# A long convolution and a mixture of experts: the table of filter taps is written out in full in memory, and the second pass loads longer pieces of it

## The chip, the cores and the metric

The kernel runs on one core of a Trainium2 chip. The metric is device time in microseconds (us), the median of several executions. The core has TensorE (PE, matrix products), VectorE (DVE), ScalarE (ACT), GpSimd (POOL) and SyncE (SP, which computes nothing and issues DMAs here). SP, ACT and POOL each have a DMA queue of their own, and all queues share 16 DMA engines.

## The reference

Two layers with residual connections over x of shape 8 x 4096 x 512, all in float32. The first is a long convolution along the sequence whose 4096 taps per channel come from 16 decaying exponentials; it is written with an FFT, but any causal convolution with these taps will do. The second is a mixture of 8 low-rank experts, whose outputs are only added to the first 4096 of the 32768 tokens.

```python
def _L0_attn_ref(x, delta, alpha, beta, gamma, omega):
    residual = x * omega
    p, a = sigmoid(delta), sigmoid(alpha)
    q = 1.0 - p * a
    kernel = p * beta * exp(t[None, None, :] * log(q))
    k = einsum('dnl,dn->dl', kernel, gamma * scale)
    out = irfft(rfft(xt, n=2*l) * rfft(k, n=2*l), n=2*l)[..., :l]
    return swapaxes(out, -1, -2) + residual

x = x + _L0_attn_ref(_layernorm(x), ...)
...
for e in range(E):
    mask = (bin_ids == e)
    h = gelu(xr @ w1A[e].T @ w1B[e])
    out = out + mask * (h @ w2A[e].T @ w2B[e])
y = zeros((T, hs)).at[tok].add(flat_w[order] * out)
x = x + y
```

## The kernel before

The sequence is cut into chunks of 128 steps. Inside a chunk the convolution is a product with a 128 x 128 Toeplitz matrix per channel (PE, L1470); what comes from earlier chunks goes through a state of 16 values per channel (L1457, L1272, L1482). The batch is done in two halves, the **first pass** (g = 0) and the **second pass** (g = 1). Each pass has four x tiles of 128 channels; a tile has eight blocks, and each block 16 channels in two units. A unit is centred by POOL and DVE (L582, L1234), scaled by DVE (L1245), multiplied by PE, and added back into x by DVE (L1256).

The Toeplitz matrices are made in SBUF from taps. `taps_d` in memory holds for each of 32 blocks 8 pairs of channels, and per pair 128 taps and 32 zeros, each as two values, one per channel. Row p of the matrix is the same run of taps shifted by p places. `load_weights` on SP (L727 to L739) therefore loads a block's first 32 rows with overlapping reads: 32 partitions, for each 8 runs of 256 values (1 KB), each partition starting two values later (L736). ACT then turns the order and copies the rows to all 128 partitions (L975, L976, L982). Four such blocks fit into `wide`, so a load waits until ACT has used the block four back (`s_rev`), and the decay load behind it (L739) until POOL has (`s_wd`). After each `load_weights` SP issues some of the tile's stores and x loads (L697, L795, L680), in order and on one queue; the next tile starts when all 16 pieces of its x have landed (`s_x`).

Between the passes stands the **expert loop**: 39 tiles of 256 slots, over 427 us. In each, POOL gathers tokens by index (L614) and adds results into the output by index (L549), ACT loads rows of x for the second pass (L1042), DVE takes the statistics of the tokens two tiles ahead (L1302, L1305) and copies the product of rank 64 for PE (L1316, L1318), and PE does the products (L1565 up, L1580 down). SP loads the next tile's weights when PE is done with the buffer (`up_load`, L827) and, in 16 tiles at the loop's start, stores one piece of the last x tile of the first pass (`store_last`, L832). The first four of these go out together, the other twelve one by one in a loop over `j` from 4 to 15.

Of the kernel before, what the change touches and what calls it, by code (L numbers as in the profile page):

```python
# [14 lines left out]
F32 = mybir.dt.float32  # L15
# [5 lines left out]
P = 128  # L21
# [6 lines left out]
def wait(eng, sem, value):  # L28

    if isinstance(value, int) and value <= 0:  # L30
        return
    eng.wait_ge(sem, value)


def now(eng, *values):

    for v in values:
        if not isinstance(v, int):
            eng.compute_val(v)
# [9 lines left out]
def build(nc, x, delta, alpha, beta, gamma, omega, ew, ei, w1a, w1b, w2a, w2b, out, ei_experts=8):  # L49
# [11 lines left out]
    NK = D // KD  # L61
    SB = KD // 2
# [11 lines left out]
    PIECES = 16  # L74
    PR = P // PIECES
    YP = CH // PR
    assert YP % 2 == 0
    LAG = 3 * PIECES // 8
    ZR = P // 4
    assert UC == 8 and NH == 2 and HB * NH == B and NL % LBUF == 0  # L80

    E = ei_experts
# [28 lines left out]
    with ctx:  # L111
# [3 lines left out]
        def sem(name):  # L115
            return ctx.enter_context(nc.semaphore(name))


        taps_d = nc.dram_tensor("taps_d", [NK, SB, P + ZR, 2], F32).ap()
        decay_d = nc.dram_tensor("decay_d", [NK, P, N, KD], F32).ap()  # L120

        y_d = nc.dram_tensor("y_d", [T + 1, D], F32).ap()
# [34 lines left out]
        par = cen_row[0:NU, 0:8 * P].rearrange("p (a b) -> p a b", a=8)  # L157
        zero = xn_row[:, D + 2 * NQ * E:D + 2 * NQ * E + 4 * ZR].rearrange("p (a z) -> p a z", a=2)

        o = D + 2 * NQ * E + 4 * ZR  # L160
        slot_init = xn_row[0:NSC, o:o + 2 * P].rearrange("c (p w) -> c p w", w=2)
# [28 lines left out]
        taps_in = wide[:].rearrange("p (s m) -> p s m", s=SB)  # L190
# [77 lines left out]
        s_w = [sem(f"s_wk{k}") for k in range(WB)]  # L268
# [15 lines left out]
        s_wl1 = sem("s_wl1")  # L284
        s_outb = sem("s_outb")
        s_copy = sem("s_copy")

        s_idx = sem("s_idx")
        s_rt = sem("s_rt")
# [81 lines left out]
        def expert(eng, q):  # L371

            at = q if isinstance(q, int) else eng.snap(q)
            return eng.value_load(t_e[0:1, bass.ds(at, 1)], min_val=0, max_val=E - 1)
# [21 lines left out]
        def _(pool):  # L396
# [74 lines left out]
            def clear(h):  # L471

                pool.memset(wb[:, h, :, :, 0:2 * ZR], 0.0).then_inc(s_wz, 1)

# [42 lines left out]
            for n in range(NL):  # L517
                keep(n)
                if n == LBUF - 1:
                    pool.memset(wb[:, 0, :, :, 0:2 * ZR], 0.0).then_inc(s_late, 1)  # L520
                    pool.memset(near[:], 0.0).then_inc(s_late, 1)
# [146 lines left out]
        def _(sp):  # L668
            def piece(g, t, j, per=PR):

                v = ((t + g) % 2) * P + j * per, g * P + j * per, (t % DG) * P
                return [a if isinstance(a, int) else sp.snap(a) for a in v]
# [26 lines left out]
            for k in range(LBUF):  # L699
# [6 lines left out]
            sp.dma_start(slot_d.rearrange("(c p) w -> c p w", p=P), slot_init).then_inc(s_slot0, 16)  # L706
            sp.dma_start(y_d[T:T + 1].rearrange("a (p z) -> (a p) z", z=4 * ZR),
                         zero[0:D // (4 * ZR)].rearrange("p a z -> p (a z)")).then_inc(s_yz, 16)
# [15 lines left out]
            sp.wait_ge(s_dec, 16 * NK)  # L724
            sp.wait_ge(s_tab, 16)

            def load_weights(i, k):  # L727

                kb = i % NK if isinstance(i, int) else sp.snap(i % NK)
                row = taps_d[bass.ds(kb, 1)].rearrange("k s i d -> k (s i d)")  # L730
                dec = decay_d[bass.ds(kb, 1)].rearrange("k s n d -> (k s) (n d)")
                turned, placed = 2 * (i - WB + 1), i - WB + 1
                now(sp, turned, placed)
                wait(sp, s_rev, turned)

                src = bass.AP(row.tensor, row.offset, [[2, ZR], [2 * (P + ZR), SB], [1, 2 * P]])  # L736
                sp.dma_start(taps_in[k * ZR:(k + 1) * ZR], src).then_inc(s_w[k], 16)
                wait(sp, s_wd, placed)
                sp.dma_start(dk[:, k, :], dec).then_inc(s_dk[k], 16)  # L739

# [7 lines left out]
            def tile(g, t, first, final):  # L748
                second = t == g * DG + 1
                for b in range(BT):  # L750
                    if not (first and b == 0) and not (final and b + WB > BT):
                        load_weights(t * BT + b + WB - 1, (b + WB - 1) % WB)
# [49 lines left out]
            def tiles(g):  # L802
                t0 = g * DG
                if g == 0:
                    for k in (2, 3):
                        load_weights(k, k)
                tile(g, t0, True, False)
                for t in range(t0 + 1, t0 + DG - 1):
                    tile(g, t, False, False)
                tile(g, t0 + DG - 1, False, True)  # L810
# [12 lines left out]
            def up_load(q, k):  # L823
                row = sp.snap(expert(sp, q) * RANK)
                wait(sp, s_up, 4 * (q - 1))
                for h in range(2):
                    sp.dma_start(w1bs[h * RANK:(h + 1) * RANK, k, :],  # L827
                                 w1b[bass.ds(row, RANK), h * (FF // 2):(h + 1) * (FF // 2)]).then_inc(s_wu[k], 16)

            def store_last(j):  # L830
                r0, row, d0 = piece(0, DG - 1, j)
                sp.dma_start(o_rows[:, row:row + PR, d0:d0 + P], xb_row[:, r0:r0 + PR, :]).then_inc(s_outb, 16)  # L832
# [18 lines left out]
            for j in range(YP, PIECES):  # L851
                up_load(5 + j - YP, (5 + j) % 2)
                sp.wait_ge(s_outb, 16 * j)
                store_last(j)
            up_load(5 + PIECES - YP, 1)
            with sp.Fori((6 + PIECES - YP) // 2, (NQ - 1) // 2) as p:
                for k in range(2):
# [1 line left out]
            up_load(NQ - 1, 0)  # L859

            sp.wait_ge(s_a, NQ)
            for k in range(WB):
                load_weights(NK + k, k)
            sp.wait_ge(s_dv, 2 * DV_STATS)
# [778 lines left out]
```

## Time and profile before

| | us |
|---|---|
| median of 3 runs | 1131.36 (1130.05 to 1132.75) |
| profiled execution, device time | 1130.1 |
| its span in the trace | 1128.3 |
| first pass, with the set-up before it | 0 to about 390 |
| expert loop | about 400 to 838 |
| second pass | about 842 to 1107 |
| last stores | to 1128 |

A row of the timeline gives the start, the length, the engine, the line of the code, what is written and read, how many instructions are merged, and in square brackets how long the engine stood idle before it and who ended that. "SPq" and "POOLq" are the queues of these engines: their rows say when a DMA was issued and how long the issue took, not how long the transfer lasted. The DMA share is the mean busy share of the 16 DMA engines; it goes over 1 where the records of packets overlap.

### The profile page before, as it was taken

The numbers are of one execution on the slowest core, as the hardware profiler recorded it, in microseconds if no ns is written. First come the engines' busy times: TensorE is split into PE (matmuls) and PEld (weight loads), VectorE is DVE, ScalarE is ACT, GpSimd is POOL, SyncE is SP. The second block draws the span as 40 slices with busy tenths as digits, with TensorE's granted clock in tenths as the row PEclk, the third lists the DMA queues.
The fourth block names the chain that finished last, engine by engine and source line by source line (L and its number), as shares of the span: only waits on it lengthen the run. The fifth ranks groups of instructions, "written<-read, shape, count | busy, mean of one in ns | idle before, by whom it ended". The sixth has DMA issues, their size and how long they took to land. (4 is left out here: it accounts for less than half of the span.)

```text
span 1128.3 us, 32813 instructions
## 1 busy us (share of the span) xinstructions
PE 923.3 (82%) x11452; PEld 747.3 (66%) x11452; DVE 815.3 (72%) x1360; ACT 785.0 (70%) x1151; POOL 604.6 (54%) x674
## 2 busy tenths in 40 slices
PE   1770598888958868999999999999987888886881
PEld 1550476767747756777777777777766777775771
DVE  5877898988869433566676777766656989796891
ACT  2782598989959734565656566565566989897890
POOL 4344786868765134566666666666655323332330
PEclk9995799999989979999999999999998999899896
DMA  7999799999999986999999889899749989999986
GB/s 243 386 401 353 199 259 227 275 233 296 300 282 320 260 226 191 237 264 293 287 264 253 240 228 257 222 245 241 181 103 252 221 208 280 243 303 291 303 193 150
DMA packets 391625, 288.01 MB, mean 255 GB/s; under 512 B 125416, under 2 KB 339080, under 8 KB 391042
## 3 DMA queue, kind: packets, MB, share of 16 engines
q1 hardware_dynamic: 347458, 211.88, 69.2%
q0 software_dynamic: 19520, 36.26, 14.4%
q10 hardware_dynamic: 24576, 38.94, 10.5%
q8 instruction: 43, 0.70, 0.3%
q14 instruction: 28, 0.23, 0.1%
HBM read 197.41 MB, written 100.61 MB: 264 GB/s over the span
## 5 line engine op out<-in xcount | busy, mean ns | idle before, releaser
L1470 PE MATMUL ps<-xn,wb 128*128 128x128 f32 x2048 | 275.2, 290 | 0.0
L1071 ACT ACTIVATE cen<-ps 128x1024 f32<-128x1024 f32 x156 | 155.8, 1024 | 166.6 <-PE ps L1565 164.0
L1470 PEld LDWEIGHTS ps<-xn,wb 128*128 128x128 f32 x2048 | 250.5, 200 | 17.6 <-issue 3.3
L582 POOL TENSOR_TENSOR cen<-xb,mean 128x512 f32<-128x512 f32 x128 | 142.9, 1117 | 216.7 <-DVE state L1272 157.1
L1245 DVE TENSOR_TENSOR xn<-cen,rstd 128x1024 f32<-128x1024 f32 x128 | 174.9, 1366 | 50.8 <-POOL cen L582 40.8
L1457 PE MATMUL ps<-xn,near 128*32 128x128 f32 x2048 | 86.9, 289 | 125.8 <-DVE xn L1245 76.8
L1565 PE MATMUL ps<-carry,wb 64*128 64x256 f32 x1248 | 169.8, 402 | 8.9 <-issue 5.3
L1580 PE MATMUL ps<-cen,xn 128*64 128x128 f32 x2496 | 160.7, 276 | 0.1
L1580 PEld LDWEIGHTS ps<-cen,xn 128*64 128x64 f32 x2496 | 136.3, 137 | 36.7 <-ACT cen L1071 28.4
L1256 DVE TENSOR_TENSOR xb<-xb,ps 128x1024 f32 (+1 forms) x128 | 152.9, 1194 | 10.0 <-PE ps L1482 10.0
L975 ACT ACTIVATE wb<-wide 32x1024 f32<-32x1024 f32 x126 | 144.4, 1146 | 16.8 <-DMA wide<-taps_d 14.2
L1457 PEld LDWEIGHTS ps<-xn,near 128*32 128x32 f32 x2048 | 52.1, 113 | 148.7 <-issue 71.3
L1565 PEld LDWEIGHTS ps<-carry,wb 64*128 64x128 f32 x1248 | 113.5, 189 | 38.5 <-issue 26.9
L1302 DVE BATCH_NORM_STATS2 tstat<-wide 128x6 f32<-128x512 f32 x78 | 53.9, 693 | 106.4 <-DMA wide<-y_d,pick_g 106.3
L976 ACT ACTIVATE wb<-wide 32x768 f32<-32x768 f32 x126 | 114.9, 912 | 1.5
L614 POOL DMA_INDIRECT wide<-y_d,pick_g x78 | 88.1, 1130 | 46.5 <-POOL pick_g L611 34.6
L466 POOL DMA_INDIRECT slot_d<-rowf,posi x64 | 107.1, 1673 | 10.5 <-issue 10.5
L1234 DVE TENSOR_TENSOR cen<-xb,mean 128x512 f32<-128x512 f32 x128 | 90.2, 704 | 11.0 <-DMA xb<-L_attn_x 10.9
L1482 PE MATMUL ps<-state,carry 32*128 32x128 f32 x2048 | 94.3, 299 | 0.0
L1103 DVE BATCH_NORM_STATS2 wb<-xb 128x512 f32 (+1 forms) x128 | 78.4, 679 | 18.7 <-DMA xb<-L_attn_x 18.2
L1482 PEld LDWEIGHTS ps<-state,carry 32*128 32x128 f32 x2048 | 69.7, 187 | 25.3 <-issue 24.4
L956 ACT ACTIVATE shift_s<-ps,coef 128x124 f32<-128x124 f32 x128 | 45.6, 356 | 57.3 <-PE ps L1457 55.7
(173 smaller groups left out, 1261.6 us busy)
## 6 DMA issues: line engine op xcount, KB each, us to landing
xb<-L_attn_x SPq DMA_DIRECT2D x96, 512.0 KB
out<-xb SPq DMA_DIRECT2D x72, 512.0 KB, 6.6
xb<-L_attn_x SPq DMA_DIRECT2D x32, 1024.0 KB, 10.2
xb<-L_attn_x ACTq DMA_DIRECT2D x128, 256.0 KB
out<-xb SPq DMA_DIRECT2D x88, 256.0 KB, 4.5
wb<-L_ffn_w_B SPq DMA_DIRECT2D x78, 256.0 KB
wide<-taps_d SPq DMA_DIRECT2D x62, 256.0 KB, 6.1
dk<-decay_d SPq DMA_DIRECT2D x62, 128.0 KB, 4.9
```

Of the source, the lines that this page charges most:

```text
L466: pool.indirect_dma_start(out=slot_d, out_offset=bass.IndirectOffsetOnAxis(ap=pos_col[:, c:c + 1], axis=0), in_=row_col[:, 2 * c:2 * c + 2 ...
L582: pool.tensor_tensor(cen[:, k, 0:QB // 2].rearrange("p b r d -> p r b d"), unit_view(pool, g, i, k)[:, :, 0:UC // 2] .rearrange("p r (b d) ...
L975: act.activation(dst[0:ZR], src, ACT.Copy)
L976: act.activation(dst[ZR:2 * ZR, :, :, ZR:P], src[:, :, :, 0:P - ZR], ACT.Copy).then_inc(s_rev, 1)
L1071: act.activation(act_h[:, b % 2].rearrange("p f t -> p (f t)"), ps[:, 2 * (b % 2):2 * (b % 2) + 2, :].rearrange("p a t -> p (a t)"), ACT.G ...
L1245: dve.tensor_tensor(xn[:, k].rearrange("p (b d) r -> p b d r", d=2), cen[:, k].rearrange("p b r d -> p b d r"), rstd[:, g * P:(g + 1) * P] ...
L1256: dve.tensor_tensor(view, view, ps[:, QB * k:QB * k + QB, 0:2 * P] .rearrange("p b (d r) -> p r b d", d=2), ALU.add).then_inc(s_ev, 1)
L1457: ins = pe.matmul(ps[b * 2 * N:(b + 1) * 2 * N, QB * k, 2 * P:3 * P], near[:, h, k * QB + b, d:d + 2, :].rearrange("p z n -> p (z n)"), xn ...
L1470: ins = pe.matmul(ps[:, QB * k + b, d * P:(d + 1) * P], wb[:, h, k * QB + b, d, :], xn[:, k, 2 * b + d, :], start=(b > 0 and d == 0), stop ...
L1482: ins = pe.matmul(ps[:, QB * k + b, d * P:(d + 1) * P], carry[rows, k, d * P:(d + 1) * P], state[rows, k, :], start=False, stop=True, skip ...
L1565: ins = pe.matmul(ps[:, 2 * (b % 2) + h, f * QT:(f + 1) * QT].rearrange("p (a t) -> p a t", a=2), w1bs[half_rows, k, c * P:(c + 1) * P], r ...
L1580: ins = pe.matmul(ps[h * RANK:(h + 1) * RANK, 4, 0:P], w2as[:, (f // 2) * (FC // 2) + 2 * b + f % 2, :], act_h[:, b % 2, f, side * P:(side ...
```

## The change

A second table, `tapx_d`, holds the 32 shifted rows of every block written out: 32 blocks x 32 rows x 2048 values, 8 MB. It is filled on SP's queue from memory to memory during the expert loop: copy p writes row p of all 32 blocks, 256 runs of 1 KB. After each of the twelve single stores come up to three copies, 32 in all. In the second pass `load_weights` reads a block's 32 rows from this table, each as one run of 8 KB. A wait for all copies stands ahead of the second pass's first tap load.

```diff
+    XP = 3
+        tapx_d = nc.dram_tensor("tapx_d", [NK, ZR, 2 * SB * P], F32).ap()
+            def widen_taps(p):
+                src = bass.AP(taps_d.tensor, taps_d.offset + 2 * p,
+                              [[2 * SB * (P + ZR), NK], [2 * (P + ZR), SB], [1, 2 * P]])
+                sp.dma_start(tapx_d[:, p, :].rearrange("k (s m) -> k s m", s=SB), src).then_inc(s_tapx, 16)
...
-                src = bass.AP(row.tensor, row.offset, [[2, ZR], [2 * (P + ZR), SB], [1, 2 * P]])
-                sp.dma_start(taps_in[k * ZR:(k + 1) * ZR], src).then_inc(s_w[k], 16)
+                if isinstance(i, int) and i >= NK:
+                    sp.dma_start(taps_in[k * ZR:(k + 1) * ZR].rearrange("p s m -> p (s m)"), tapx_d[kb])\
+                      .then_inc(s_w[k], 16)
+                else:
+                    src = bass.AP(row.tensor, row.offset, [[2, ZR], [2 * (P + ZR), SB], [1, 2 * P]])
+                    sp.dma_start(taps_in[k * ZR:(k + 1) * ZR], src).then_inc(s_w[k], 16)
...
                 store_last(j)
+                for p in range(XP * (j - YP), min(XP * (j - YP + 1), ZR)):
+                    widen_taps(p)
...
             sp.wait_ge(s_a, NQ)
+            sp.wait_ge(s_tapx, 16 * ZR)
             for k in range(WB):
                 load_weights(NK + k, k)
```

On SP, in the expert loop, one iteration of the loop over `j` before (the two loads of weights for the next tile, then the store of an x piece):

```order
L827 DMA wb<-L_ffn_w_B 64x1024
L827 ISA
L827 DMA wb<-L_ffn_w_B 64x1024
L832 DMA out<-xb 128x8x128
L374 TENSOR_LOAD t_e
```

The same iteration after; line numbers are those of the changed file, where L841 is the weight load, L846 the store and L735 the copy:

```order
L841 DMA wb<-L_ffn_w_B 64x1024
L841 ISA
L841 DMA wb<-L_ffn_w_B 64x1024
L846 DMA out<-xb 128x8x128
L735 DMA tapx_d<-taps_d 32x8x256 x3
L378 TENSOR_LOAD t_e
```

Three copies now stand between the store and the next tile's weight loads. On SP at the start of the second pass, taps, decays and the first x pieces before:

```order
L737 DMA wide<-taps_d 32x8x256
L739 DMA dk<-decay_d 128x256
L680 DMA xb<-L_attn_x 128x8x128 x4
L737 DMA wide<-taps_d 32x8x256
L739 DMA dk<-decay_d 128x256
```

And after, where L747 is the tap load:

```order
L747 DMA wide<-tapx_d 32x2048
L753 DMA dk<-decay_d 128x256
L684 DMA xb<-L_attn_x 128x8x128 x4
L747 DMA wide<-tapx_d 32x2048
L753 DMA dk<-decay_d 128x256
```

Nothing changes place there; the tap load alone has another source and 32 runs for 256. The other engines' instructions are the same as before.

## Rows read from the trace of the kernel before

**Rows 1.** The page's busy tenths in 40 slices of the span, PE and DMA.

```profile
PE   1770598888958868999999999999987888886881
...
DMA  7999799999999986999999889899749989999986
```

**Rows 2.** Windows: stretch, length, busy us by engine, granted clock, DMA share, GB/s.

```profile
485.00:582.00 97.00, 94.88 (x1096) 74.25 (x1094) 65.60 (x159) 57.86 (x80) 61.68 (x71) 1.00 1.00 282
596.00:760.00 164.00, 164.00 (x1890) 127.87 (x1888) 114.68 (x272) 101.72 (x138) 106.84 (x121) 1.00 0.89 239
0.00:100.00 100.00, 49.46 (x390) 34.31 (x390) 73.16 (x138) 54.22 (x135) 39.95 (x101) 0.94 0.96 346
982.00:1030.00 48.00, 42.88 (x640) 36.42 (x632) 44.31 (x52) 46.74 (x67) 18.23 (x20) 1.00 1.10 304
```

**Rows 3.** SP in the expert loop: timeline, weight loads 596 to 760, waits 455 to 580.

```profile
500.58 1.34 SPq L827 DMA_DIRECT2D wb<-L_ffn_w_B  x2
...
567.57 0.59 SPq L832 DMA_DIRECT2D out<-xb  x1
577.23 1.14 SPq L827 DMA_DIRECT2D wb<-L_ffn_w_B  x2
...
L827 SPq DMA_DIRECT2D wb<-L_ffn_w_B x30: 468/469/495, 599.7 to 750.9; - x30
...
SPq L827 <- PE ps L1565: 96.0, 12, 8.9
```

**Rows 4.** Timeline of POOL, DVE and PE in one tile with a store.

```profile
524.16 1.17 POOL L614 DMA_INDIRECT wide<-y_d,pick_g  x1 [0.90 <-POOL pick_g L611]
...
531.18 0.69 DVE L1302 BATCH_NORM_STATS2 tstat<-wide 128x6 f32<-128x512 f32 x1 [3.55 <-DMA wide<-y_d,pick_g]
...
535.67 1.17 POOL L614 DMA_INDIRECT wide<-y_d,pick_g  x1 [0.89 <-POOL pick_g L611]
...
536.18 1.13 PE L1565 MATMUL ps<-carry,wb 64*128 64x256 f32 x8 [0.62 <-DVE carry L1318]
```

**Rows 5.** DVE's waits (us, times) before L1316, 485 to 582, then 596 to 760.

```profile
  PE ps L1550: 0.5, 1
...
  PE ps L1550: 12.8, 15
```

**Rows 6.** Timeline of DVE at three tile boundaries of the second pass.

```profile
917.39 1.46 DVE L1245 TENSOR_TENSOR xn<-cen,rstd 128x1024 f32<-128x1024 f32 x1 [1.46 <-PE ps L1470]
...
980.72 1.23 DVE L1245 TENSOR_TENSOR xn<-cen,rstd 128x1024 f32<-128x1024 f32 x1 [2.03 <-PE ps L1470]
...
1042.42 0.69 DVE L1234 TENSOR_TENSOR cen<-xb,mean 128x512 f32<-128x512 f32 x1 [5.09 <-DMA xb<-L_attn_x]
1044.20 2.00 DVE L1245 TENSOR_TENSOR xn<-cen,rstd 128x1024 f32<-128x1024 f32 x1 [1.08 <-POOL cen L582]
```

**Rows 7.** Timeline of SP's queue in the second pass.

```profile
873.52 2.69 SPq L680 DMA_DIRECT2D xb<-L_attn_x  x3
...
973.94 3.99 SPq L697 DMA_DIRECT2D out<-xb  x4
...
1025.10 1.38 SPq L737 DMA_DIRECT2D wide<-taps_d  x1
...
1027.02 8.88 SPq L680 DMA_DIRECT2D xb<-L_attn_x  x5
```

**Rows 8.** Issues of L800, memory to memory: ns min/median/max, first and last start.

```profile
L800 SPq DMA_DIRECT2D out<-y_d x4: 694/1312/2524, 366.0 to 421.7; - x4
```

**Rows 9.** Issues of taps and decays, 917 to 1036: ns min/median/max.

```profile
L737 SPq DMA_DIRECT2D wide<-taps_d x14: 430/1484/2527, 923.1 to 1035.9; - x14
...
L739 SPq DMA_DIRECT2D dk<-decay_d x13: 448/450/1248, 925.0 to 1026.5; - x13
```

**Rows 10.** Gathers at L614 from issue to landing, 485 to 582, then 596 to 760.

```profile
DMA to landing us min/median/max: 4.9/5.9/6.8
...
DMA to landing us min/median/max: 5.5/6.0/6.9
```

More of the change, by code:

```diff
@@ L79, in build @@
     ZR = P // 4
+    XP = 3
+    assert ZR <= XP * (PIECES - YP)
     assert UC == 8 and NH == 2 and HB * NH == B and NL % LBUF == 0
@@ L286, in build @@
         s_copy = sem("s_copy")
+        s_tapx = sem("s_tapx")
         s_idx = sem("s_idx")
```

## Prediction, made before the changed kernel ran

> **What bounds the kernel now.** I read the page first, for the stages: the DMA line stands at 8 or 9 tenths in 34 of the 40 slices, and PE reads 9 in slices 17 to 29 and mostly lower on both sides [rows 1]. So the expert loop in the middle runs at TensorE's pace beside a nearly full DMA system, and the two passes around it run at something else. The change puts work into the first third of the loop and takes work out of the second pass, so these are the two stages to price.
>
> *Expert loop.* The windows split it: 485 to 582 us, where SP also stores one 512 KB piece per tile, and 596 to 760 us, where it does not. DMA is 1.00 busy at 282 GB/s in the first and 0.89 at 239 GB/s in the second [rows 2]. SP's two weight loads per tile give the tile's length: 599.7 to 750.9 us holds 15 tiles, and less the 0.5 us between the two loads of the last pair that is 150.7/14 = 10.76 us; in the store stretch the first loads of two pairs, at 500.58 and 577.23, are seven tiles apart: 76.65/7 = 10.95 us [rows 3]. PE is busy for 164.0 of 164 us in the second stretch and 94.9 of 97 in the first [rows 2]. So PE sets 10.76 us, and the stores already cost 0.19 us a tile. One tile shows by what way: GpSimd issues a gather at 524.16, VectorE waits 3.55 us for its tokens and begins their statistics at 531.18, GpSimd makes the deviation of these and only then issues the next gather, at 535.67, and PE stands 0.62 us for VectorE's copy at L1318 [rows 4]. That is a ring: gather, statistics, deviation, next gather. It turns in 535.67 - 524.16 = 11.5 us here, more than PE's 10.76. How much room VectorE has over PE is read from its wait at L1316: 12.8 us over 15 tiles without stores (0.85 a tile), 0.5 us over 9 tiles with them [rows 5]. In the store stretch the cover is gone, and that is where the change adds transfers.
>
> *Second pass.* There ScalarE (46.7 of 48 us busy) and VectorE (44.3) set the pace [rows 2], and VectorE is stopped only at tile boundaries. The boundary near 1037 us is the bad one: 5.09 us for the x tile's DMA and 1.08 us for GpSimd's share of the same tile; near 980 us the wait is 2.03 us for PE, and the boundary at 917 us shows 1.46 us of that kind [rows 6], although the last pieces of its x tile were issued by 876 us [rows 7]. So what late x costs in this pass is 5.09 + 1.08 at one boundary and 2.03 - 1.46 = 0.57 at another: 6.7 us. Behind the 1042 us is a full queue: SP needs 8.88 us to issue the last five x pieces, 1.8 each, up to 1035.9 [rows 7], and DMA is 1.10 busy at 304 GB/s [rows 2]. Tap loads stand in that line ahead of the last x pieces.
>
> **The change part by part.**
>
> *(a) 32 copies in memory in the loop.* SP gets three behind each store of iterations 4 to 13 and two in iteration 14. Each reads and writes 256 pieces of 1 KB, 256 KB in all, so 768 KB a tile for 10.67 tiles' worth. SP's own time: the nearest issue of a copy from memory to memory is L800, 0.69 to 2.52 us [rows 8]; a tap issue with as many pieces took 0.43 at the least [rows 9]. Three take 1.3 to 7.6 us. Behind them is the next weight load, which today waits 96.0 us in 12 times, 8.0 each, for PE [rows 3]; this covers the issue, so it costs nothing. The wait in the following iteration is for earlier stores, which stand ahead of the copies in the queue, and changes little.
>
> The transfers are the cost. A tile now moves 282 GB/s x 10.95 us = 3.09 MB; with 0.79 MB more it is 3.87 MB. No row shows the loop with this load, so the rate is bounded by the two full stretches: 346 GB/s in the first 100 us and 304 GB/s in the second pass [rows 2]. At 346 the tile takes 11.2 us, 0.25 more; at 304 it takes 12.7 us, 1.8 more. The loop's pieces (rows of x, tokens, weights) are like the first stretch's, the stores and copies like the second's, so I take the middle, 325 GB/s: 11.9 us, about 0.97 us more a tile. Times 10.67: **+10.4 us**, with ends +2.7 and +19.2. Where this stall goes: weight loads and x rows have room, the ring of gathers has none [rows 5], so I expect it as VectorE waiting for tokens and PE for VectorE.
>
> The Trainium skill ("DMA: Bandwidth & Descriptors", section "Queues, rings and completion order") says that a DMA engine changes between queues only at packet ends, and that a packet can hold up to 64 descriptors; by it a gather could stand behind whole copies, which is a rival below. The rows speak against it so far: gathers land after a median of 5.9 us with the 512 KB stores in the tile and 6.0 without them [rows 10].
>
> *(b) The new wait for the copies, before the second pass's tap loads.* The last copies stand behind the store that goes out at 567.57 us; the wait stands behind all weight loads, and SP still issues these at 750.9 [rows 3]. Over 180 us lie between: nothing.
>
> *(c) Tap loads of the second pass: 32 pieces of 8 KB for 256 of 1 KB.* The bytes stay the same, 256 KB, into the same 32 partitions. Lower bound of the gain: bytes set the time, 0. Upper bound: a tap issue takes 1.48 us median in the full stretch; if it fell to what the decay load behind it takes, 0.45, each load would free 1.03 us [rows 9]. Between the release of the stores at 973.94 and the last x issue at 1035.9 six tap loads stand in the line, the last at 1025.10 [rows 7], so at most 6.2 us there, and with the 0.57 of the boundary before it the ceiling of 6.7 us holds. I take a third, 0.35 us a load (the bytes are unchanged, which is nearer to the lower end; only the per-piece share can go): 6 x 0.35 = 2.1, plus some 0.4 at the boundary before: **-2.5 us**, with ends 0 and -6.7. Behind the end nothing new comes late: VectorE's own work sets the pace once x is there.
>
> The skill's page "SBUF — State Buffer", section "Door 1: The DMA port swizzle", says that 32 partitions reach only 8 of 16 ports, before and after alike; by that rule the load would not get faster at all and the sum would be 2.5 us higher. No row here tells the two apart.
>
> *(d) Everything else* (first pass, tail of stores to 1128 us, all compute instructions) is the same.
>
> **Sum.** 1130.1 us (the profiled execution) + 10.4 - 2.5 = 1138.0. That execution lies 1.3 us under the median of the runs, 1131.36, so the forecast is **1139.3 us**, 0.7% slower.
>
> **The rivals.**
>
> *The loop hides the copies, and the result is faster.* Place: the store stretch. For it: gathers landed no later with the stores than without (5.9 and 6.0 us) [rows 10], and 8.0 us of SP's wait a tile is free. It decides if the mixed traffic can run at 346 GB/s or more: then a tile costs at most 0.25 us, 0 to 2.7 in all, of which I take 1. With -5 in the second pass, which needs 0.75 us saved a load: 1131.4 + 1 - 5 = 1127.4. Against it: DMA is at 1.00 already in just these tiles, and no stretch with 512-byte pieces ran above 304.
>
> *The two cancel.* Copies at their lower end, +2.7, and the central gain, -2.5: 1131.6, no change.
>
> *Gathers stand behind whole copies, much slower.* Each tile's gather is late by all the three copies' time: 0.79 MB at 304 GB/s = 2.6 us, times 10.67 = 27.6. Then 1131.4 + 27.6 - 2.5 = 1156.5. For it: the ring has no room [rows 5]. Against it: the landings above.
>
> *The long pieces bring nothing* (a piece of 8 KB costs as much as eight of 1 KB): the forecast without (c), 1141.8; it lies within the forecast's own spread.
>
> **How the numbers follow.** Forecast (with the long pieces worth something or nothing) 0.55, its own range 1134 to 1150; hidden 0.22; cancel 0.13; behind whole copies 0.10. A measurement of this kernel can tell about 0.2% from no change, 2.3 us. Faster is the second case, 0.22; same the third, 0.13; slower the first and the last, 0.65. The range reaches into both sides: up to 1152, just over the upper end of the copies with no gain (1131.4 + 19.2 = 1150.6), and down to 1126.5, just under the hidden case; that leaves out most of the slowest rival and the better part of the fastest.
>
> **What would show it.** Right: between 500 and 570 us the tile length (distance of SP's weight loads) goes from 10.95 to 11.5 or 12.5 us, VectorE's wait for gathered tokens and PE's for L1318 grow, DMA stays at 1.0 or above with GB/s over 300; after 580 us the length is 10.76 again. In the second pass the tap issue falls well under 1.48 us and the x wait near 1042 shrinks by 1 to 3 us. Wrong: the tile length stays under 11.1 us (the copies are hidden), or the x wait near 1042 vanishes altogether (the pieces' number, not their bytes, was what the queue paid for). If the loop grows but PE waits for weights at L1565 rather than for VectorE, then the price was right and the way wrong.

## The result, and the profile after

The changed kernel takes **1141.26 us** (median of 9 runs, 1137.34 to 1145.83) against 1132.39 for the kernel before, run beside it (10 runs, 1130.05 to 1136.62). The ratio is 1.0079 [1.0058, 1.01]: 8.9 us slower. The forecast was 1139.3, 7.9 slower.

The profiled execution of the changed kernel took 1146.94 us, 5.7 above its median. The one of the kernel before, 1130.1, lies 2.3 under its median of these runs. So the two traces stand 16.8 us apart where the medians stand 8.9 apart. The traces show where the time goes; how much it is must be taken from the ratios. The ratios are of fast executions; the one slow one, 3407.85 us of the kernel with long loads only, is left out.

Line numbers have moved: the gather is L618 (was L614), its deviation L626 (L622), the statistics of the tokens L1319 (L1302), PE's weight product L1582 (L1565), VectorE's two copies before it L1333 and L1335 (L1316 and L1318), the weight loads L841 (L827). The copies are L735, the new tap loads L747.

The page of the changed kernel, in the same 40 slices as [rows 1]:

```profile
PE   2770588879878688988899999999986888886882
...
DMA  6999899999999795999999998989739899899986
```

PE reads 8 in slices 18 to 20, where the copies run and where it read 9; behind them the 9s are back. Windows of the changed kernel, columns as in [rows 2]; the first is a stretch in which copies run, the second one in which they are done:

```profile
494.00:590.00 96.00, 83.74 (x944) 64.88 (x944) 55.88 (x135) 51.75 (x70) 56.21 (x61) 1.00 1.08 314
619.00:735.00 116.00, 115.99 (x1340) 90.21 (x1338) 80.38 (x194) 72.93 (x99) 76.94 (x87) 1.00 0.90 240
```

and the same two stretches of the kernel before:

```profile
494.00:590.00 96.00, 93.93 (x1078) 72.81 (x1076) 64.50 (x156) 58.93 (x81) 61.81 (x70) 1.00 0.99 280
619.00:735.00 116.00, 116.00 (x1348) 90.57 (x1346) 81.83 (x195) 71.17 (x97) 75.53 (x88) 1.00 0.89 238
```

The count of matmuls is a ruler for the tile. [rows 2, 3] gave 1890 in 164 us at 10.76 us a tile, so 124 recorded matmuls a tile. 944 in 96 us are 7.61 tiles of **12.6 us**; before, 1078 are 8.69 tiles of 11.04. Behind the copies both kernels count within 0.6% of each other, so the loss of the loop lies in the tiles with copies. Its size is less sure than its place. Five more traces, of runs described below, hold these same store tiles without copies (long loads only, short taps, 128 partitions, copies later, copies by the gather): 1052 to 1076 matmuls, 11.06 to 11.32 us a tile. The trace of the kernel before is the quickest of the six and that of the changed kernel a slow one, so 1.57 us a tile is the wide end.

What the engines wait for in 494 to 590 (us in all, times, longest), first the kernel before, then the changed one:

```profile
DVE tstat L1302 <- DMA wide<-y_d,pick_g: 29.9, 17, 3.5
POOL tstd L622 <- DVE tmean L1305: 10.5, 8, 1.8
PE ps L1565 <- DVE carry L1318: 1.8, 3, 0.8
```

```profile
DVE tstat L1319 <- DMA wide<-y_d,pick_g: 39.0, 15, 4.6
POOL tstd L626 <- DVE tmean L1322: 18.4, 7, 3.4
PE ps L1582 <- DVE carry L1335: 14.0, 8, 2.4
```

Three links of one chain have grown: VectorE's wait for gathered tokens, GpSimd's wait for VectorE's statistics, and PE's wait for VectorE's copy, from 1.8 to 14.0 us. It starts with the landing of the gathers, the last number here (issues, median us from issue to landing; before, then after):

```profile
wide<-y_d,pick_g POOLq DMA_INDIRECT x17, 5.8
```

```profile
wide<-y_d,pick_g POOLq DMA_INDIRECT x16, 7.6
```

These medians are rough, because the view knows the landing of only 4 of the 17 gathers before and 8 of the 16 after; in the five other traces without copies it reads 6.3 to 7.2. Followed in the traces to the last semaphore record of every gather, the mean landing is 6.2 us in the kernel before, 6.4 to 6.7 in these five, and 7.6 in the changed kernel. So the copies add some 1.0 to 1.4 us, not 1.8.

One tile of the changed kernel, to be laid beside [rows 4]:

```profile
544.95 1.17 POOL L618 DMA_INDIRECT wide<-y_d,pick_g  x1 [0.89 <-POOL pick_g L615]
...
552.48 0.69 DVE L1319 BATCH_NORM_STATS2 tstat<-wide 128x6 f32<-128x512 f32 x1 [4.05 <-DMA wide<-y_d,pick_g]
...
555.28 0.32 POOL L626 TENSOR_SCALAR tstd<-tmean 128x2 f32<-128x2 f32 x1 [2.75 <-DVE tmean L1322]
...
557.51 1.17 POOL L618 DMA_INDIRECT wide<-y_d,pick_g  x1 [0.89 <-POOL pick_g L615]
```

The ring turns in 557.51 - 544.95 = 12.56 us, the tile's length. It was 11.5.

The second pass shows no gain. The tap loads of the stretch that corresponds to [rows 9] (ns min, median, max), and VectorE at its bad boundary, as in [rows 6]:

```profile
L747 SPq DMA_DIRECT2D wide<-tapx_d x14: 318/1430/1809, 937.5 to 1051.5; - x14
```

```profile
1058.80 0.69 DVE L1251 TENSOR_TENSOR cen<-xb,mean 128x512 f32<-128x512 f32 x1 [6.71 <-DMA xb<-L_attn_x]
1060.58 2.00 DVE L1262 TENSOR_TENSOR xn<-cen,rstd 128x1024 f32<-128x1024 f32 x1 [1.08 <-POOL cen L586]
```

The issue takes 1.43 us in the median where it took 1.48, and the wait for x is 6.71 us where it was 5.09.

### The profile page after: what moved, and what is told of

It reads as the page before. It is cut to its first block and busy times, and to the rows that moved or that the text cites. A ratio compares the mean times of both kernels' runs of the same rounds, so it can differ in the third digit from the quotient of the medians.

```text
span 1144.9 us, 32845 instructions
## 1 busy us (share of the span) xinstructions
PE 921.3 (80%) x11452; PEld 744.5 (65%) x11452; DVE 815.9 (71%) x1360; ACT 784.9 (69%) x1151; POOL 603.6 (53%) x674
## 5 line engine op out<-in xcount | busy, mean ns | idle before, releaser
L1582 PE MATMUL ps<-carry,wb 64*128 64x256 f32 x1248 | 169.7, 402 | 23.5 <-DVE carry L1335 23.5
L1582 PEld LDWEIGHTS ps<-carry,wb 64*128 64x128 f32 x1248 | 113.3, 190 | 53.8 <-issue 37.3
L1319 DVE BATCH_NORM_STATS2 tstat<-wide 128x6 f32<-128x512 f32 x78 | 53.8, 693 | 128.7 <-DMA wide<-y_d,pick_g 128.7
L618 POOL DMA_INDIRECT wide<-y_d,pick_g x78 | 89.7, 1150 | 46.5 <-POOL pick_g L615 34.6
L470 POOL DMA_INDIRECT slot_d<-rowf,posi x64 | 105.0, 1641 | 10.5 <-issue 10.5
L1251 DVE TENSOR_TENSOR cen<-xb,mean 128x512 f32<-128x512 f32 x128 | 91.6, 716 | 10.4 <-DMA xb<-L_attn_x 10.4
```

The source lines that it names most:

```text
L470: pool.indirect_dma_start(out=slot_d, out_offset=bass.IndirectOffsetOnAxis(ap=pos_col[:, c:c + 1], axis=0), in_=row_col[:, 2 * c:2 * c + 2 ...
L1582: ins = pe.matmul(ps[:, 2 * (b % 2) + h, f * QT:(f + 1) * QT].rearrange("p (a t) -> p a t", a=2), w1bs[half_rows, k, c * P:(c + 1) * P], r ...
```

## The experiments

Three sets of runs, each timed beside the kernel before on the same chip (medians of before 1133.78, 1135.36 and 1134.74). Tile lengths are matmul counts of a window divided into it, as above; the table stands at the end. Three theories were open for the loop: *A*, bytes over the rate of the DMA system, wherever the copies stand; *B*, the ring, gathers landing later; *C*, the copies' many small pieces. For the second pass: pieces against bytes. The expectations use such letters for each run anew. The diffs are shortened: `[...]` stands for what is left out, `.then_inc(...)` is dropped, and where the copies are taken out, the new load is shown against the load of the kernel before; it is that of the second pass alone.

**Copies only.** The copies stay, the second pass loads its taps in the old form.

```diff
-                if isinstance(i, int) and i >= NK:
+                if False:
                     sp.dma_start(taps_in[...], tapx_d[kb])
```

> The 32 copies in the expert loop stay; the second pass loads its taps as the kernel before does. Theory A (the change costs time in the loop alone, because the store tiles have no DMA room; the long pieces bring next to nothing): the whole loss stays, ratio 1.007 to 1.012, tile length between 494 and 590 us about 12.5 us. Rival B (the long pieces of the second pass themselves cost or gain several us): the ratio moves by more than 0.3% from that of the whole change, 1.0079: over 1.011 if the long pieces gain, under 1.005 if they cost.

Measured: 1145.15 us, ratio 1.0101 [1.0071, 1.0131]. The copies alone bring the whole loss, if not a little more.

**Long loads only.** No copies; the second pass reads 32 runs of 8 KB from x, so its matrices hold other numbers.

```diff
-                src = bass.AP(row.tensor, row.offset, [[2, ZR], [2 * (P + ZR), SB], [1, 2 * P]])
-                sp.dma_start(taps_in[k * ZR:(k + 1) * ZR], src)
+                runs = x.rearrange("b (a p m) d -> b a p (m d)", p=ZR, m=4)
+                sp.dma_start(taps_in[...].rearrange("p s m -> p (s m)"), runs[0, kb])
```

> No copies; the second pass loads runs of 8 KB of the same shape from the input x in place of the tap table, so its Toeplitz matrices hold other numbers. Theory A: the long pieces bring next to nothing, ratio 0.998 to 1.001, wait for the x tile near 1042 us between 3.5 and 6 us. Rival B (the forecast's 2.5 us or more, hidden in the whole change by the spread between executions): ratio 0.994 to 0.998 and a wait of at most 2.5 us there. Rival C (8 KB pieces into 32 partitions are slower): ratio over 1.001.

Measured: 1135.93 us, ratio 1.0016 [1.0, 1.0032]. Alone, the long pieces bring nothing. Beside the copies the medians leave room for a gain: copies only stand at 1.0101 and 1.0096 (in 8 KB runs, below), the whole change at 1.0079 and 1.0069, which is 0.2 to 0.3%, about the 2.5 us of the forecast, with intervals that overlap. The traces speak against it. From the first tap load of the second pass to the end, eight executions with long pieces took 298.8 to 303.7 us, 301.8 in the mean, and four with short ones 300.9 to 304.8, 302.5 in the mean. The queue of SP shows why (packets, MB, share of 16 engines' span), before and in this run, with spans of 1128.3 and 1136.9 us:

```profile
q1 hardware_dynamic: 347458, 211.88, 69.2%
```

```profile
q1 hardware_dynamic: 340290, 211.88, 69.0%
```

In this run there are 7168 packets fewer (32 loads of 256 became 32 of 32) and the same bytes, and the time of its packets is 784.5 us of all 16 engines, where it was 780.8. The changed kernel says the same in the full stretch alone, 120 us with 14 tap loads each (917 to 1037 of before, 933 to 1053 of after; shares of that stretch):

```profile
q1 hardware_dynamic: 66949, 33.16, 106.3%
```

```profile
q1 hardware_dynamic: 63703, 32.85, 105.2%
```

Per megabyte that is 3.85 us before and 3.84 after: no price of a piece is to be seen, between eight pieces of 1 KB and one of 8 KB. It is a mean over the queue, in which the 14 tap loads are 3.7 of the 33 MB, so a difference of a tenth in their own price would not show.

**Short taps.** No copies; of the eight runs of each piece of a partition only one is loaded in the second pass, 32 KB a block instead of 256.

```diff
-                src = bass.AP(row.tensor, row.offset, [[2, ZR], [2 * (P + ZR), SB], [1, 2 * P]])
-                sp.dma_start(taps_in[k * ZR:(k + 1) * ZR], src)
+                src = bass.AP(row.tensor, row.offset, [[2, ZR], [1, 2 * P]])
+                sp.dma_start(taps_in[k * ZR:(k + 1) * ZR, 0, :], src)
```

> No copies; the second pass loads only the first of a partition's 8 runs of 1 KB, so 32 KB a block for 256 KB, and its matrices hold stale taps for the rest. This takes away seven eighths of the price that the tap loads can have in the second pass and is the ceiling for any cheaper load. Theory A (the ceiling is the wait for late x, 6.7 us, of which 8 x 0.224 MB at 304 GB/s = 5.9 us a tile go): ratio 0.994 to 0.996, the x wait near 1042 us under 1 us. Rival B (the tap loads are not what makes x late: the stores and x pieces alone fill the queue): ratio 0.998 or more and over 3 us of wait left.

Measured: 1123.30 us, ratio 0.991 [0.9886, 0.9934]: 10.5 us, and no wait for x at the bad boundary. SP's queue, with a span of 1120.6 us:

```profile
q1 hardware_dynamic: 340290, 204.54, 66.5%
```

It has exactly as many packets as the run with long loads, and is 35.6 us of engine time below before (0.692 x 1128.3 - 0.665 x 1120.6) for 7/8 of 32 loads. By this estimate a load of 256 KB in pieces of 1 KB takes 35.6/28 = 1.27 us of all 16 engines, 206 GB/s; two executions with the same bytes differed by 3.7 us above, so a tenth of it is unsure. With equal packets, fewer bytes gained 10.5 us where long pieces gained nothing: bytes are the price, not pieces.

**Copies later.** The same three copies a tile, moved to the tiles that have no store (from tile 18 on).

```diff
-                for p in range(XP * (j - YP), min(XP * (j - YP + 1), ZR)):
-                    widen_taps(p)
...
+            for q in range(6 + PIECES - YP, NQ - 1):
+                up_load(q, q % 2)
+                n = q - (6 + PIECES - YP)
+                for p in range(XP * n, min(XP * (n + 1), ZR)):
+                    widen_taps(p)
```

> The whole change, but the 32 copies stand three to a tile behind the weight loads of tiles 18 to 28, where no stores run (SP's loop is written out for this). A tile there moves 239 GB/s x 10.76 us = 2.57 MB, with the copies 3.36 MB. Theory A (bytes at the rate that the full DMA system gives, 310 GB/s in the changed kernel): 3.36/310 = 10.8 us a tile, next to nothing lost, ratio 0.998 to 1.002. Rival B (gathers stand behind the runs of the copies, whatever room there is): the same 1.5 us a tile as with the stores, ratio 1.008 or more, tile length 12 us or more in these tiles.

Measured: 1143.03 us, ratio 1.0078 [1.0057, 1.0098]. Its window, to be read against 619 to 735 of before:

```profile
619.00:735.00 116.00, 108.70 (x1246) 84.80 (x1248) 76.06 (x185) 66.47 (x90) 73.14 (x82) 1.00 1.00 289
```

A tile there takes 11.54 us. Its bytes (238 GB/s x 10.67 us + 0.79 MB = 3.33 MB) would have gone through in 10.6 us at the 314 GB/s of the changed kernel, but only 289 are reached. Theory A, bytes over a rate, falls: by it these tiles would have kept their length. The rival set against it in the expectation, the same delay as beside the stores with 12 us or more a tile, is not met either: the price is smaller here.

**One copy a tile**, over 32 tiles.

```diff
-                for p in range(XP * (j - YP), min(XP * (j - YP + 1), ZR)):
-                    widen_taps(p)
+                widen_taps(j - YP)
...
+            for q in range(6 + PIECES - YP, NQ - 1):
+                up_load(q, q % 2)
+                widen_taps(q - 6)
```

> The whole change, with one copy in each of 32 tiles: behind the twelve single stores and then behind the weight loads of tiles 18 to 37. Theory B (each copy delays the landing of the gathers, some 0.3 to 0.5 us a copy, and the ring of gathers passes it on where VectorE has no room): 12 store tiles x 0.4 = 5 us, nothing in the later tiles, which have 0.85 us of room; ratio 1.003 to 1.006. Rival A (only the sum of bytes counts, at 312 GB/s): 3.09 + 0.26 = 3.35 MB is 10.74 us, nothing lost anywhere; ratio 0.999 to 1.002.

Measured: 1145.17 us, ratio 1.0083 [1.0057, 1.0109]; I had expected less. In the tiles without stores a single copy costs 0.55 us (11.22 by 1282 matmuls in 116 us, against 10.67 of before and 10.69 to 10.81 in three more traces without copies there), although VectorE has 0.85 us of room there [rows 5]. Spreading the copies pays nothing.

**Copies placed by the gather.** Copies later as above, and SP waits ahead of them for VectorE's token statistics (which here count up s_ch), since the next gather comes soon after these; the aim was that the copies go out behind it.

```diff
             for q in range(6 + PIECES - YP, NQ - 1):
                 up_load(q, q % 2)
                 n = q - (6 + PIECES - YP)
+                if XP * n < ZR:
+                    sp.wait_ge(s_ch, 2 * q + 4)
```

> As with the late copies (three a tile from tile 18 on), but SP waits in each tile until VectorE has the statistics of the tokens just gathered and only then issues the copies, so that they meet the adds into the output and not the gather. Same bytes in the same tiles. Theory B: the gathers land after 6.0 to 6.3 us again, the tile is 10.76 to 10.95 us, ratio 0.999 to 1.003. Rival A (the bytes, wherever they stand): landings of 6.8 us and tiles of 11.4 to 11.5 us as with the late copies, ratio 1.006 to 1.010.

Measured: 1160.42 us, ratio 1.0222 [1.0193, 1.025]. The placement missed its aim. SP's queue and the gather in this run:

```profile
625.82 1.86 SPq L735 DMA_DIRECT2D tapx_d<-taps_d  x3
628.45 1.22 SPq L841 DMA_DIRECT2D wb<-L_ffn_w_B  x2
628.55 1.17 POOL L618 DMA_INDIRECT wide<-y_d,pick_g  x1 [0.89 <-POOL pick_g L615]
```

and in the run with copies later, with the same copies in the same tiles:

```profile
628.00 1.22 SPq L841 DMA_DIRECT2D wb<-L_ffn_w_B  x2
629.26 1.90 SPq L735 DMA_DIRECT2D tapx_d<-taps_d  x3
630.79 1.17 POOL L618 DMA_INDIRECT wide<-y_d,pick_g  x1 [0.89 <-POOL pick_g L615]
```

The copies now go out 2.7 us before the gather instead of 1.5, and the weight loads have moved from ahead of the copies to behind them, 0.1 us before the gather. Gathers land after 8.0 us (6.8), and a tile takes 12.98. The window of this run:

```profile
619.00:735.00 116.00, 101.14 (x1108) 78.95 (x1106) 66.05 (x161) 59.08 (x80) 64.09 (x71) 0.96 1.02 261
```

PE stands 116 - 101.1 = 14.9 us where it stood 7.3 with copies later, and all of it is for VectorE's copy, none for weights:

```profile
PE ps L1584 <- DVE carry L1337: 14.9, 8, 2.6
```

Besides, its granted clock is 0.96, which makes a recorded matmul 91 ns long for 86 (busy time over count): of the 2.3 us a tile by which this run is longer than before (10.67), 0.65 is this and 1.67 is waiting, where late copies waited 0.73. Same bytes, same tiles, over twice the waiting: the place in the tile sets the price. Two things moved in it, the copies' lead over the gather and the weight loads behind them, and no run takes them apart.

**Copies in 8 KB runs.** As copies only, but each copy takes 32 runs of 8 KB.

```diff
-                sp.dma_start(tapx_d[:, p, :].rearrange("k (s m) -> k s m", s=SB), src)
+                runs = x.rearrange("b (a p m) d -> b a p (m d)", p=ZR, m=4)
+                sp.dma_start(tapx_d[p], runs[0, p])
```

> The 32 copies stand where the change puts them and move 256 KB each, but as 32 runs of 8 KB that start on even addresses (from the input x into the new table, which nobody reads); the second pass loads its taps as the kernel before. Bytes set the price: ratio as with the copies alone, 1.007 to 1.013, tile of 12.0 us or more from 500 to 590 us. Rival (the number of pieces, or their uneven starts, sets it): ratio under 1.005, tile under 11.4 us.

Measured: 1145.30 us, ratio 1.0096 [1.007, 1.0122], beside 1.0101 for copies only. Theory C falls: the number of the copies' pieces doesn't matter either, as far as these intervals tell.

**The whole change again**, as the comparison for that set.

> The changed kernel once more, beside the others on one chip. All theories: ratio 1.006 to 1.011, tile 12.0 to 12.6 us between 494 and 590 us, gathers landing after 6.8 to 7.6 us.

Measured: 1142.92 us, ratio 1.0069 [1.0046, 1.0093], beside 1.0079 before.

**The ring cut.** The changed kernel, and on GpSimd the next gather goes out ahead of the deviation, which waits for VectorE's statistics. The two are independent.

```diff
-                if is_in(q, NQ - 2):
-                    deviation(q + 2, k)
                 if is_in(q, NQ - 3):
                     gather(q + 3, 1 - k)
+                if is_in(q, NQ - 2):
+                    deviation(q + 2, k)
```

> The whole change, and on GpSimd the gather of tile q + 3 stands ahead of the deviation of tile q + 2 instead of behind it. Then a gather waits for its buffer alone and not for the tokens gathered before it: the ring is cut, the bytes are the same. Theory B (the ring alone turns the copies into time): tiles of 10.8 to 11.3 us from 494 to 590 us, ratio to the kernel before 0.997 to 1.002. Rival A (in the tiles with stores DMA is simply full, 3.88 MB at 312 GB/s): still 12.2 to 12.6 us, ratio 1.006 to 1.011.

Measured: 1137.37 us, ratio 1.0026 [1.0003, 1.005]. Two thirds of the loss are gone (0.79% to 0.26%); theory B of the expectation, the ring alone, had 0.997 to 1.002 and is just missed. Its window and its waits in 494 to 590:

```profile
494.00:590.00 96.00, 91.61 (x1062) 71.60 (x1060) 65.45 (x156) 54.94 (x75) 60.23 (x70) 1.00 1.08 335
```

```profile
DVE tstat L1319 <- DMA wide<-y_d,pick_g: 13.7, 14, 2.2
DVE carry L1333 <- PE ps L1567: 10.2, 8, 3.4
PE ps L1582 <- DMA wb<-L_ffn_w_B: 3.3, 3, 1.3
```

VectorE waits 13.7 us for tokens instead of 39.0, PE's waits for L1335 show no more, and VectorE waits for PE again. PE still stands 96 - 91.6 = 4.4 us, and 3.3 of them are for weights, for which it showed no wait in the trace of the changed kernel (and one of 2.7 us in that of the kernel timed again). The DMA system moves 335 GB/s at the same share of 1.08 at which it moved 314: that share was not a limit.

**The same exchange in the kernel before.** The edit above on the kernel before.

> The kernel before with the same exchange on GpSimd. Theory B: the store tiles fall from 10.95 us to 10.76 and VectorE's wait for tokens shrinks; 2 to 3 us, ratio 0.996 to 0.999. Rival A (DMA room decides, not the order): ratio 0.999 to 1.002.

Measured: 1132.24 us, ratio 0.9984 [0.9963, 1.0005]. A tile with a store goes from 11.04 to 10.80 us; over the whole kernel it can't be told from no change.

```profile
494.00:590.00 96.00, 95.32 (x1102) 74.20 (x1101) 65.58 (x159) 59.74 (x81) 61.36 (x71) 1.00 1.07 280
```

This is the fairer measure for the two kernels with copies and the exchange, timed in the same set. Against its 1132.24 us, the ring cut with copies beside the stores, 1137.37, still loses 5.1 us, where the whole change lost 7.6 to 8.9. By the tiles the copies still cost 11.21 - 10.80 = 0.41 us, and PE's wait for weights, 3.3 us over 1062/124 = 8.56 tiles, is 0.39 of it.

**The same exchange with late copies.**

> The late copies (three a tile from tile 18 on, tap loads of 8 KB) with the gather ahead of the deviation. There DMA has room (3.36 MB a tile, 10.8 us at 312 GB/s). Theory B: 10.76 to 10.9 us a tile where it was 11.5, ratio 0.996 to 1.002. Rival C (the copies delay something else in the tile as well, x rows or weights): 11.2 us a tile or more, ratio over 1.004.

Measured: 1135.04 us, ratio 1.0009 [0.9985, 1.0033], where late copies without it were at 1.0078 [1.0057, 1.0098]. Its window:

```profile
619.00:735.00 116.00, 115.53 (x1336) 90.45 (x1338) 81.52 (x196) 70.47 (x96) 74.26 (x88) 1.00 1.06 305
```

The tile is back at 10.77 us with three copies in it. This is the run that shows the way: its gathers land *later* than those of late copies (7.2 us against 6.6 over all gathers), and the tile is not longer for it, because GpSimd no longer waits for their statistics before it sends the next one. The trace is a quick one, 5.9 us under the median of this run; by medians the kernel lies 2.8 us above the kernel before with the exchange, 1135.04 against 1132.24, which these runs cannot tell from nothing.

**Taps over 128 partitions.** No copies; from block 13 of the second pass on, each 256 KB tap load goes as 128 runs of 2 KB into another buffer, over all 128 partitions.

```diff
+                if isinstance(i, int) and i >= NK + 12:
...
+                    rows = x.rearrange("b l d -> (b l) d")[kb * P:(kb + 1) * P]
+                    sp.dma_start(lag[:].rearrange("p a d -> p (a d)")[:, k * D:(k + 1) * D], rows)
+                else:
+                    sp.dma_start(taps_in[k * ZR:(k + 1) * ZR], src)
```

> No copies. In the second pass, from its 13th block on, the 256 KB of a tap load come from the input x as 128 runs of 2 KB into 128 partitions of a buffer that is free by then, and the matrices are made from stale taps. It asks why longer pieces did not help. Theory P (a load into 32 partitions is bound by the way into these partitions, so pieces do not matter and partitions do): the loads cost about half, the x wait near 1042 us falls by 3 us or more, ratio 0.994 to 0.998. Rival (256 KB cost what they cost): ratio 0.999 to 1.002.

Measured: 1131.48 us, ratio 0.9976 [0.9957, 0.9996]. The boundary of this run:

```profile
1041.86 0.69 DVE L1242 TENSOR_TENSOR cen<-xb,mean 128x512 f32<-128x512 f32 x1 [4.04 <-DMA xb<-L_attn_x]
```

The ratio lies at the weak end of the expected 0.994 to 0.998 and at the edge of what can be told; the wait fell by 1.05 us from the 5.09 of the kernel before, not by 3 or more. That wait is 5.1 to 8.3 us in the twelve other profiled executions with whole tap loads into 32 partitions, with long pieces or short; this run lies below all of them. The second pass as a whole, 297.7 us from its first tap load, lies just under the quickest of these, 298.8. That partitions matter is not shown by it.

The tiles of the expert loop, each in a stretch in which its copies run (before: in both). The last two columns are the landing of the gathers, by the view's rough median and as the mean of all gathers:

| kernel | ratio to before | stretch | matmuls | tile us | DMA share | GB/s | view's median us | mean of all us |
|---|---|---|---|---|---|---|---|---|
| before | | 494:590 | 1078 | 11.04 | 0.99 | 280 | 5.8 | 6.2 |
| changed | 1.0079 | 494:590 | 944 | 12.61 | 1.08 | 314 | 7.6 | 7.6 |
| copies only | 1.0101 | 494:590 | 972 | 12.25 | 1.08 | 327 | 6.8 | 7.1 |
| copies in 8 KB runs | 1.0096 | 494:590 | 986 | 12.07 | 1.04 | 327 | 7.4 | 7.3 |
| changed, ring cut | 1.0026 | 494:590 | 1062 | 11.21 | 1.08 | 335 | 6.3 | 6.5 |
| before, ring cut | 0.9984 | 494:590 | 1102 | 10.80 | 1.07 | 280 | 7.3 | 7.4 |
| before | | 619:735 | 1348 | 10.67 | 0.89 | 238 | 6.0 | 6.0 |
| copies later | 1.0078 | 619:735 | 1246 | 11.54 | 1.00 | 289 | 6.8 | 6.6 |
| one copy a tile | 1.0083 | 619:735 | 1282 | 11.22 | 0.95 | 255 | 6.4 | 6.3 |
| copies by the gather | 1.0222 | 619:735 | 1108 | 12.98 | 1.02 | 261 | 8.0 | 8.1 |
| copies later, ring cut | 1.0009 | 619:735 | 1336 | 10.77 | 1.06 | 305 | 7.2 | 7.2 |

With the ring as it was, the tiles grow by roughly what the gathers land later, in the mean of all; with the ring cut they no longer follow the landings (7.4 us and 10.80, 7.2 us and 10.77).

No version beats the kernel before by more than can be measured, among those that compute all of it.

## Why the prediction was right, and where it was not

**(a) The copies: sign, place and way right, the price by luck.** The bytes of a tile were forecast as 3.87 MB; 314 GB/s x 12.61 us = 3.96 MB were moved in the profiled execution. The rate was taken as 325 and was 314, and the tile grew by 1.57 us where 0.97 was forecast. This execution is dear, though. By medians, the three kernels with copies in the store tiles, one of them timed twice, lost 7.6 to 11.4 us, which over 10.67 tiles is 0.7 to 1.1 us each; that is around the forecast and well inside its ends, +2.7 to +19.2. One reason given for the low rates, that no stretch with 512-byte pieces ran above 304 GB/s, did not hold: the store tiles, whose stores are such pieces, moved 314 to 335 with the copies.

The way was forecast in [rows 4, 5] and holds: the ring gather, statistics, deviation, next gather turned in 12.56 us, VectorE waited for tokens, PE for VectorE's L1335 (L1318), not for weights. The two runs with the ring cut show it: with the same copies, 0.79% became 0.26%, and 0.78% became 0.09%. Against the kernel before with the same exchange 0.45% and 0.25% are left, so beside the stores the ring carries a third to two thirds of the price, and without stores most of it. What is left beside the stores is a wait that the forecast had given room, PE's for weights.

But the step that turned bytes into time, the bytes of a tile over a rate taken between two stretches, is not how it works. The same 0.79 MB a tile cost 1.0 to 1.6 us beside the stores (12.07 to 12.61 against 11.04), 0.87 (11.54 - 10.67) without them, and 2.3, 0.65 of it by the clock, when they left earlier against the gather. With the ring cut they cost 0.4 beside the stores and 0.1 without. The DMA system had the room: it moved 335 GB/s with the ring cut. What the copies add is time from issue to landing, and a ring that cannot start the next gather before the last one is digested pays for it. The right term would have been the landing of a gather behind the copies, an estimated +1.0 to +1.4 us (6.2 to 6.7 without copies, 7.6 with them), less what room the ring had.

**The landings.** Against the rival in which gathers stand behind whole copies I set that they land no later with stores than without [rows 10]. The reading was weak: it rests on the few gathers whose landing the view knows. Over all gathers the kernel before has 6.2 us with stores and 6.0 without, and three more traces without copies (long loads only, short taps, 128 partitions) have 6.5 to 6.7 and 5.8 to 5.9, so the stores delay gathers too, and the copies more: 7.6. The rival's price, 2.6 us a tile, was too high for the changed kernel, but copies by the gather came to 2.3, 1.67 of it waiting. The Trainium skill ("DMA: Bandwidth & Descriptors", section "Queues, rings and completion order") lets an engine change queues only between packets; the later landings agree with it, but no run here tells it from a plain longer line, so which of the two delays the gather stays open.

**(b) The wait for the copies** cost nothing, as forecast: the last copy is issued at 582.4 us, the first new tap load at 842.2.

**(c) The long pieces: wrong.** 2.5 us were forecast, nothing came that can be told (1.0016 [1.0, 1.0032] alone; 0.7 us between the means of the second pass). The step that failed is the value "a third of 1.03 us a load", a per-piece share guessed between two ends; the runs lie at its lower end, bytes set the time. The rival "long pieces bring nothing", 1141.8, is what the kernel did. The bound above was mis-sized too: late x was said to cost 6.7 us in all, while short taps gained 10.5, so the tap loads also hold work elsewhere in the pass. Of the Trainium skill, the rule weighed in that step ("SBUF — State Buffer", section "Door 1: The DMA port swizzle"), by which 32 partitions reach half the ports before and after alike, agrees with the result in that the longer pieces changed nothing; spreading the loads over 128 partitions gave 0.9976 [0.9957, 0.9996], which is too close to no change to show the rule itself.

**What would show it.** Tile 11.5 to 12.5: 12.6 in the profiled execution. DMA at 1.0 or above, over 300 GB/s: 1.08 and 314. After the copies the old length: yes. The tap issue well under 1.48: no, 1.43. The x wait 1 to 3 us shorter: no, 6.71 for 5.09.

**What fell on the way.** That bytes over the rate set the price (copies later), that pieces do (copies in 8 KB runs), that a single copy would be absorbed by VectorE's room (one a tile), that the ring alone makes the price beside the stores (ring cut), and my own placing behind the gather.

**What stays open.** Why one late copy costs 0.55 us, when its gathers land 0.3 us later; what of the late landing is the gather's own queueing and what is weight and x rows pushed back; how much of the price beside the stores the late weights make while the ring is closed; and whether more partitions help a tap load.

## What to carry to other kernels

Before adding transfers to a loop whose bytes still have room, look for a ring that goes through a DMA (gather, a computation on what it brought, next gather): such a ring pays for later landing even where bandwidth is left. If the next transfer does not depend on the computation, issue it first; here the exchange of two steps on GpSimd took back a third to two thirds of the loss beside the stores, and most of it where there were no stores. Then look for the next wait: here it was for weights. And the 1 KB pieces of this kernel gained nothing by being made longer; cutting their bytes to an eighth gained 10.5 us.

## What the runs showed of the hardware

- The busy share of the DMA engines is no measure of room. At 1.08 they moved 314 GB/s in the changed kernel and 335 with the ring cut; at 1.02 they moved 261 with the copies by the gather; the kernel before moved 280 at 0.99, and with the ring cut 280 at 1.07.
- No price of a piece showed in loads into 32 partitions, in 256 pieces of 1 KB or 32 of 8 KB: SP's queue took 3.85 and 3.84 us per megabyte in the full stretch of the second pass, of which the tap loads are a ninth. From memory to memory the kernels' ratios are alike (1.0101 and 1.0096, each to 0.3%). The Trainium skill ("DMA: Bandwidth & Descriptors", section "Specifications") sets the size for full rate at 512 B; that pieces of 1 KB gain nothing agrees.
- PE's granted clock was lower in two stretches in which PE stood much. With copies by the gather it was 1.00 (2.4 GHz) in 619 to 650 us, in which PE was busy for 26.6 of 31 us, and 0.94 and 0.93 in the stretches that followed, so a part of them at the lower level, 1.2 GHz (first two lines). In the changed kernel timed again it was 0.96 in 494 to 590 (last line), where PE was busy for 85.1 of 96 us; but in its first trace, busy for 83.7 of the same 96 us, it stayed at 1.00. So standing alone does not tell when the clock falls.

```profile
619.00:650.00 31.00, 26.55 (x304) 20.51 (x302) 15.59 (x37) 16.73 (x24) 17.53 (x18) 1.00 1.01 262
650.00:680.00 30.00, 26.02 (x298) 20.54 (x296) 18.81 (x47) 14.68 (x20) 16.30 (x20) 0.94 1.03 270
```

```profile
494.00:590.00 96.00, 85.08 (x942) 65.73 (x940) 58.67 (x144) 49.58 (x67) 54.18 (x62) 0.96 1.08 307
```
